# Edge messages of a graph network: weights scaled four ways into PSUM by ScalarE, selections compared with a PSUM row

### What is the reference?

```python
s = s @ W_up_s * inv                                # 32 scalars of a node
v = jnp.einsum('nui,uw->nwi', v, W_up_v) * inv      # 32 vectors of 3 components
h = silu(edge_feats @ A1 + b1)
h = silu(h @ A2 + b2)
w0, w1, w2, w3 = jnp.split(h @ A3, 4, axis=1)       # 4 x 32 weights of an edge
ss, vs = s[sender], v[sender]
y_s, y_v = edge_attrs[:, :1], edge_attrs[:, 1:4]
out_s0 = ss * y_s * w0
out_s3 = jnp.einsum('eui,ei->eu', vs, y_v) / R3 * w3
out_v1 = ss[:, :, None] * y_v[:, None, :] * w1[:, :, None]
out_v2 = vs * y_s[:, :, None] * w2[:, :, None]
mji = jnp.concatenate([out_s0, out_s3, out_v1..., out_v2...], axis=1)
message = segment_sum(mji, receiver) / 10.0
```

### Which lines change?

ScalarE multiplies the weights of an edge by all four attributes, one instruction per tile and attribute, for two weights at a time, from PSUM into PSUM, in pairs of tiles. VectorE multiplies the gathered rows by these, and adds the three components with one reduction. The selections compare the receivers' places, precomputed once, with a row of 1 to 128 that lies in PSUM, in place of the ring of patterns in SBUF. To have the banks, both perceptron layers share one bank, and the weights and the window sums have two banks each instead of three. The arithmetic that prepares a further round, and which runs only where receivers were missed, goes from VectorE to GpSimd and out of the common path. Layouts of A3 and W_out, and the loads of two small constants (base_turn, iota), follow.

```diff
-        p1_bank, p2_bank = banks[0], banks[1]
-        weight_bank, acc_bank = banks[2:5], banks[5:8]
+        mlp_bank, weight_bank, scaled_bank, acc_bank = banks[0], banks[1:3], banks[3:5], banks[5:7]
+        slot_bank = banks[7][:, 0:P].rearrange("p (j n) -> p j n", j=1)
...
 # TensorE
                     def mlp1(g):
...
-                            pe.wait_ge(e_h1, g)
-                        pe.matmul(p1_bank[:], a1[:, b * P:(b + 1) * P], feats[:, s % 2, :],
+                            pe.wait_ge(e_h2, g)
+                        pe.matmul(mlp_bank[:], a1[:, b * P:(b + 1) * P], feats[:, s % 2, :],
                                   start=True, stop=True).then_inc(e_p1, 1)
...
                     def mlp3(hg):
...
-                        if hg >= 3:
-                            pe.wait_ge(e_msg, hg - 2)
+                        if hg >= 2:
+                            pe.wait_ge(e_scaled, 2 * (hg - 1))
...
                     for g in range(NGROUP):
-                        mlp1(g + 3)
+                        mlp1(g + 2)
+                        mlp3(2 * g + 2)
+                        sum_receivers(2 * g)
                         mlp2(g + 2)
-                        for half in range(2):
-                            mlp3(2 * g + 2 + half)
-                            sum_receivers(2 * g + half)
+                        mlp3(2 * g + 3)
+                        sum_receivers(2 * g + 1)
...
 # ScalarE
-                    def by_scalar_attr(hg):
+                    def by_attributes(pair):
+                        hg, i = divmod(pair, 2)
+                        w = weight_bank[hg % 2][:].rearrange("p (j v r u) -> p j v r u", j=HALF, v=2, r=2)
+                        wy = scaled_bank[i][:].rearrange("p (j v k u) -> p j v k u", j=2, v=2, k=4)
                         act_e.wait_ge(e_w, hg + 1)
-                        if hg >= 2:
-                            act_e.wait_ge(e_msg, hg - 1)
-                        for j in range(HALF):
-                            tile = hg * HALF + j
-                            last = act_e.activation(scaled[:, hg % 2, j].rearrange("p v u -> p (v u)"),
-                                                    weight_bank[hg % 3][:, j * P:j * P + 2 * MUL], ACT.Copy,
-                                                    scale=attr[:, 0, tile:tile + 1])
+                        if pair >= 2:
+                            act_e.wait_ge(e_free, pair - 1)
+                        for j in range(2):
+                            tile = hg * HALF + 2 * i + j
+                            for k in range(4):
+                                last = act_e.activation(wy[:, j, :, k, :], w[:, 2 * i + j, :, min(k, 1), :], ACT.Copy,
+                                                        scale=attr[:, k, tile:tile + 1])
                         last.then_inc(e_scaled, 1)
...
                     for g in range(NGROUP):
-                        by_scalar_attr(2 * g)
-                        silu1(g + 3)
-                        by_scalar_attr(2 * g + 1)
+                        by_attributes(4 * g)
+                        by_attributes(4 * g + 1)
+                        silu1(g + 2)
+                        by_attributes(4 * g + 2)
+                        by_attributes(4 * g + 3)
                         silu2(g + 2)
...
 # VectorE
-                    dve.tensor_tensor(rel[:], dst[:], base_row[:], ALU.subtract).then_inc(e_rel, 1)
+                    dve.tensor_copy(slot_bank[:, 0], iota[:]).then_inc(e_rel, 1)
...
                     def selections(hg):
...
-                        at = ring_place(hg)
-                        dve.tensor_tensor(select[:, hg % 2], patterns[:, at:at + HALF, :],
+                        dve.tensor_tensor(select[:, hg % 2], slot_bank.to_broadcast([P, HALF, P]),
                                           rel[:, hg * HALF:(hg + 1) * HALF].rearrange("p (j n) -> p j n", n=1)
                                           .to_broadcast([P, HALF, P]), ALU.is_equal).then_inc(e_sel, 1)
...
+                    def products(pair):
+                        hg, i = divmod(pair, 2)
+                        tiles = slice(2 * i, 2 * i + 2)
+                        m, along = msg[:, hg % 2, tiles], side[:, hg % 2, tiles]
+                        row = sender[:, hg % 4, tiles].rearrange("p j (k u) -> p j k u", k=4)
+                        wy = scaled_bank[i][:].rearrange("p (j v k u) -> p j v k u", j=2, v=2, k=4)
+                        dve.wait_ge(e_scaled, pair + 1)
+                        dve.tensor_tensor(along, row[:, :, 1:4, :], wy[:, :, 1, 1:4, :], ALU.mult).then_inc(e_side, 1)
+                        dve.tensor_tensor(m[:, :, 0:4], row[:, :, 0:1, :].to_broadcast([P, 2, 4, MUL]), wy[:, :, 0],
+                                          ALU.mult)
+                        dve.tensor_tensor(m[:, :, 4:7], row[:, :, 1:4, :], wy[:, :, 1, 0:1, :].to_broadcast([P, 2, 3, MUL]),
+                                          ALU.mult).then_inc(e_free, 1)
+
                     def messages(hg):
...
                         dve.wait_ge(e_gather[hg % 4], 16 * HALF * (hg // 4 + 1))
-                        dve.tensor_tensor(mine, row[:, :, 1:4, :], side, ALU.mult).then_inc(e_side, 1)
-                        dve.wait_ge(e_scaled, hg + 1)
-                        dve.tensor_tensor(one[:, :, 0], row[:, :, 0], w[:, :, 2], ALU.mult).then_inc(e_plain, 1)
...
-                        dve.tensor_tensor(m[:, :, 7], one[:, :, 1], w[:, :, 3], ALU.mult).then_inc(e_msg, 1)
+                        products(2 * hg)
+                        products(2 * hg + 1)
+                        dve.wait_ge(e_side, 2 * hg + 2)
+                        dve.tensor_reduce(msg[:, hg % 2, :, 7, :], side[:, hg % 2].rearrange("p j k u -> p j u k"),
+                                          mybir.AxisListType.X, ALU.add).then_inc(e_msg, 1)
...
-                    dve.tensor_scalar(dst[:], dst[:], -float(P), None, ALU.add).then_inc(e_rel, 1)
-                    dve.wait_ge(e_rel, 2)
-                    dve.tensor_scalar(wrap[:], dst[:], 0.0, float(TURN), ALU.is_lt, ALU.mult).then_inc(e_rel, 1)
-                    dve.wait_ge(e_rel, 3)
-                    dve.tensor_tensor(dst[:], dst[:], wrap[:], ALU.add).then_inc(e_rel, 1)
-                    dve.wait_ge(e_rel, 4)
...
 # VectorE, ahead of the recurrent steps
+                    dve.tensor_tensor(rel[:], rel[:], base_turn[:], ALU.add).then_inc(s_slot, 1)
+                    dve.wait_ge(s_slot, 1)
+                    dve.tensor_scalar(not_below, rel[:], float(P), -float(P), ALU.is_gt, ALU.mult).then_inc(s_slot, 1)
+                    dve.wait_ge(s_slot, 2)
+                    dve.tensor_tensor(rel[:], rel[:], not_below, ALU.add).then_inc(s_slot, 1)
+                    dve.wait_ge(s_slot, 3)
+                    dve.tensor_tensor(rel[:], rel[:], inside, ALU.mult).then_inc(s_slot, 1)
```

More of the change, by code:

```diff
@@ L65 @@
 WINDOW_OF = {int(tile): i for i, w in enumerate(WINDOWS) for tile in w}
[L66 to L73, removed]
 def build(nc, t):
@@ L92, in build @@
         base_row = sb("base_row", [P, EDGE_TILES])
+        base_turn = sb("base_turn", [P, EDGE_TILES])
+        iota = sb("iota", [P, P])
         src_index = sb("src_index", [P, EDGE_TILES], I32)
@@ L115, in build @@
         acc = shared[:, 0:NODE_TILES * MSG].rearrange("p (n f) -> p n f", f=MSG)
-        ring_flat = shared[:, NODE_TILES * MSG:NODE_TILES * MSG + RING * P]
-        patterns = ring_flat.rearrange("p (r n) -> p r n", n=P)
         banks = [ps(f"bank{i}", [P, 512]) for i in range(8)]
@@ L184, in build @@
             in_rows = pool_of[:, 0:8 * CHUNK].rearrange("p (s n) -> p s n", s=8)
-            w_ih, inside, inside2 = (pool_of[:, (8 + i) * CHUNK:(8 + i) * CHUNK + cols]
-                                     for i, cols in ((0, CHUNK), (1, EDGE_TILES), (3, EDGE_TILES)))
+            w_ih = pool_of[:, 8 * CHUNK:9 * CHUNK]
             seq_index = sb("seq_index", [P, NODE_TILES * STEPS], I32, scope=scope)
@@ L190, in build @@
             dst_int = flat_view(lin_t).bitcast(I32)[:, 0:EDGE_TILES]
+            not_below = flat_view(lin_t)[:, 0:EDGE_TILES]
             count = sb("count", [P, 1], scope=scope)
@@ L202, in build @@
             up = sb("up", [P, 2, 4, P], scope=scope)
+            inside = up[:].rearrange("p s j d -> p (s j d)")[:, 0:EDGE_TILES]
             s_wts, s_idx, s_rest = sem("s_wts"), sem("s_idx"), sem("s_rest")
@@ L211, in build @@
             s_ig, s_fc, s_prep, s_count = sem("s_ig"), sem("s_fc"), sem("s_prep"), sem("s_count")
-            s_split, s_new, s_hi = sem("s_split"), sem("s_new"), sem("s_hi")
+            s_split, s_new, s_hi, s_slot = sem("s_split"), sem("s_new"), sem("s_hi"), sem("s_slot")
             first = 4
@@ L234, in _ @@
                     sp.dma_start(base_row[:], t["base_row"]).then_inc(s_const, 16)
+                    sp.dma_start(base_turn[:], t["base_turn"]).then_inc(s_const, 16)
```

(126 more changed lines are left out.)

### What does the profiler show before the change?

The page is one execution under the profiler, slowest core; times in us unless marked ns, Lnnn a source line. Parts: engine busy times, 40 slices in busy tenths (PEclk is TensorE's granted clock), DMA queues, the critical chain, the costliest instruction groups (busy, mean ns, idle before and its releaser), DMA issues. The chain is left out here.

```text
span 2342.9 us, 30527 instructions
## 1 busy us (share of the span) xinstructions
PE 1972.0 (84%) x10250; PEld 1530.8 (65%) x10250; DVE 1720.8 (73%) x4013; ACT 1021.6 (44%) x2257; POOL 1660.3 (71%) x1672
## 2 busy tenths in 40 slices
PE   6599999999999999998787788878778877878766
PEld 5477778777777787777565555555555555555545
DVE  5477777777777777777677777777777777777767
ACT  3556666666666666665532222322222222223211
POOL 0777777777777777775377777777777777777760
PEclk8799999999999999999899988999999999898989
DMA  8777777777777777775221222222122122121211
GB/s 317 230 226 236 241 225 211 211 210 211 210 211 211 211 211 210 210 211 172 83 54 50 55 52 50 53 54 54 50 55 53 50 54 54 50 54 49 51 40 56
DMA packets 120887, 310.28 MB, mean 132 GB/s; under 512 B 29042, under 2 KB 42460, under 8 KB 120604
## 3 DMA queue, kind: packets, MB, share of 16 engines
q0 software_dynamic: 93264, 273.00, 41.4%
q1 hardware_dynamic: 27468, 35.33, 4.4%
HBM read 288.95 MB, written 19.26 MB: 132 GB/s over the span
## 5 line engine op out<-in xcount | busy, mean ns | idle before, releaser
L664 POOL DMA_INDIRECT sender<-table,src_index x832 | 861.0, 1035 | 290.8 <-issue 290.8
L373 POOL DMA_INDIRECT shared<-gates,seq_index x833 | 788.3, 946 | 306.3 <-issue 251.7
L713 PE MATMUL bank<-msg,select 128*128 128x256 f32 x1664 | 471.8, 433 | 220.1 <-DVE msg L808 166.0
L449 ACT ACTIVATE bank<-bank,bias 128x512 f32<-128x512 f32 (+1 forms) x663 | 416.9, 633 | 369.3 <-PE bank L408 327.2
L396 PE MATMUL bank<-ident,shared 128*128 128x128 f32 x3332 | 453.3, 280 | 98.0 <-DMA shared<-gates,seq_index 79.4
L713 PEld LDWEIGHTS bank<-msg,select 128*128 128x128 f32 x1664 | 335.4, 212 | 297.6 <-issue 245.0
L396 PEld LDWEIGHTS bank<-ident,shared 128*128 128x128 f32 x3332 | 388.2, 143 | 186.9 <-DMA shared<-gates,seq_index 116.3
L739 ACT ACTIVATE h<-bank,b 128x512 f32<-128x512 f32 x104 | 71.5, 687 | 748.6 <-PE bank L679 748.6
L408 PE MATMUL bank<-h_hi,w_lo 128*128 128x512 f32 (+1 forms) x832 | 353.3, 425 | 0.0
L408 PE MATMUL bank<-h_hi,w_hi 128*128 128x512 f32 (+1 forms) x832 | 321.9, 387 | 0.0
L408 PE MATMUL bank<-h_lo,w_hi 128*128 128x512 f32 (+1 forms) x832 | 319.9, 385 | 0.0
(11 more groups left out here) (91 smaller groups left out, 2246.6 us busy)
## 6 DMA issues: line engine op xcount, KB each, us to landing
shared<-gates,seq_index POOLq DMA_INDIRECT x833, 3.7
sender<-table,src_index POOLq DMA_INDIRECT x832, 2.6
gates<-shared SPq DMA_DIRECT2D x49, 256.0 KB, 3.8
feats<-attr_in SPq DMA_DIRECT2D x13, 256.0 KB, 2.7
x<-x_nodes_in SPq DMA_DIRECT2D x12, 256.0 KB, 3.8
table<-up SPq DMA_DIRECT2D x12, 256.0 KB, 2.3
out<-x SPq DMA_DIRECT2D x12, 256.0 KB
shared<-x_t_in SPq DMA_DIRECT2D x3, 704.0 KB, 9.8
```

The costliest lines, as they stand in the source:

```text
L373: pool.indirect_dma_start(out=rows[:, k % SLOTS, j, :], out_offset=None, in_=t["gates"], in_offset=bass.IndirectOffsetOnAxis(ap=seq_index[ ...
L449: act_e.activation(candidate[:, k % 2, 0:width] if gate == 2 else values, values, ACT.Tanh if gate == 2 else ACT.Sigmoid, bias=bias2[:, ga ...
L664: pool.indirect_dma_start(out=sender[:, hg % 4, j, :], out_offset=None, in_=t["table"], in_offset=bass.IndirectOffsetOnAxis(ap=src_index[: ...
L713: last = pe.matmul(acc_bank[i % 3][:, 0:MSG], select[:, hg % 2, j, :], msg[:, hg % 2, j].rearrange("p k u -> p (k u)"), start=(tile in FIR ...
```

### How long did it take before?

| | |
|---|---|
| time, median of 3 runs | 2351.48 us (2349.61 to 2352.31) |
| the profiled execution's own time | 2344.67 us |
| its span in the trace | 2342.9 us |
| busy share of the span: PE, PEld | 84%, 65% |
| DVE | 73% |
| ACT | 44% |
| POOL | 71% |
| mean granted TensorE clock | 0.941 of full speed |

### Faster or slower?

Change in run time: -3.3%.

The changed kernel takes 2272.41 us (median of 8 runs, 2271.1 to 2273.37), the kernel before 2350.86 us beside it (8 runs, 2348.18 to 2352.85). The ratio is 0.9666, with a 95% interval of 0.9656 to 0.9677: 78.4 us, or 3.3%, less.

The account below looks back on a forecast made before the run. The prediction took GpSimd's gathers to bound the edge stage: 75 us less from gathers, about 2 us saved after the loop and as much added ahead, some 5 us given back, about 70 us in sum; 2282 us, range 2265 to 2345.

Parts of the forecast that it names:

- GpSimd bounds the edge stage: Edge stage: GpSimd issues 832 gathers, about 1.335 us per tile, 5.34 us per half-group of four, never waiting for anything else.
- VectorE operations with two SBUF inputs hold the gathers up: Edge loop: gathers take 1035 ns because such operations hold up GpSimd; with one input in PSUM, about 945 ns.
- A gain of 75 us from the gathers: Edge stage: 832 gathers, each 90 ns shorter, take 75 us off the path that sets the end.
- ScalarE has room for four times the scalings: Edge loop: 16 scalings per half-group instead of four, with the silus about 4.1 us, below the gathers' 4.98 us.
- scalings which write PSUM would not overlap: Edge loop, rival: ScalarE needs 5.85 us per half-group, time about 2457 us; chance of a slower kernel 0.16.
- VectorE needs about 4 us of the 4.98: Edge loop: VectorE loses several small operations, gains one reduction; about 4 us per half-group, against 4.98 us of gathers.
- About 2 us leave the path behind the loop, as much comes on ahead of it: Around the edge loop: three VectorE steps after it save about 2 us; added slot arithmetic and loads ahead cost as much.
- Some 5 us given back by the tighter loop: Edge loop: one shared perceptron bank and two weight banks instead of three may give back some 5 us.

### Why was the prediction right?

The time was forecast at 2282 us and came out at 2272.4 us, within the range, and the mechanism is the one that was given. The main cause of the gain is that GpSimd, which bounds the edge stage with 832 gathers of sender rows issued one after the other, is no longer held up by VectorE: the mean gather went from 1035 to 945 ns. Over 832 gathers that is 74.6 us, where the two traces differ by 71.1 us.

- *GpSimd bounds the edge stage.* Right, before and after. Over six kernels, those before and after the change and four between them, the span moved with the gathers' busy time to within 4.3 us, while ScalarE's busy time over the whole kernel went from 1021.6 to 1538.1 us by the change with at most the 2.3 us of new waits below. The mean granted TensorE clock rose as well, from 0.941 to 0.962, but no part of the gain is left for it: from the first to the last gather of the edge stage GpSimd's time fell by 72.3 us, of which the shorter gathers make 74.6, and its idle time did not shrink but grew by 2.3.
- *VectorE operations with two SBUF inputs hold the gathers up.* Right, and shown. The selections are the VectorE comparisons that make the 0/1 matrices for four tiles at once: with the row that they compare with put back in SBUF, and nothing else, the kernel took 2326.9 us and the gathers 1010 ns; with the scaled weights put back, 2307.4 us and 984 ns; with both, 2341.9 us and 1024 ns. The Trainium skill, on the page "SBUF — State Buffer", section "Who interferes with whom", says that a VectorE instruction with two SBUF inputs contends with a GpSimd instruction that reads SBUF, and that the order of issue decides who is blocked; the traces agree in that the two contend and their timing decides, since a gather that starts 0.04 us after a product with the scaled weights in SBUF took 1.12 us, and one that starts 0.01 us after it 0.94. Both of these started behind the product, so by the recorded starts the turn lies a few hundredths of a microsecond after it, and not where the two start together. The same section infers that such an operation would not stall the making of descriptors; here it stalls gathers that take their indices from SBUF, and the measurement decides. Which part of a gather waits, the reading of the indices or another, no run shows.
- *A gain of 75 us from the gathers.* Right: 74.6 us. The forecast took the undisturbed gather from the recurrent stage, 946 ns, whose VectorE operations mostly have a PSUM input; after the change the edge stage has the same 945 ns.
- *ScalarE has room for four times the scalings.* Right: about 4.1 us per half-group of four tiles was forecast, and 16 scalings took 3.35 us and a silu 0.69, together 4.04 us, below the 4.98 us of four gathers. That scalings which write PSUM would not overlap, the way to a slower kernel, did not come about: one started every 0.20 us, although a single one lasts 341 ns.
- *VectorE needs about 4 us of the 4.98.* Right: from 1200 to 2200 us of the changed kernel it was busy for 763.7 us of 1000, which is 3.8 us per half-group.
- *About 2 us leave the path behind the loop, as much comes on ahead of it.* The first half is right: from the last gather to the end 71.1 us became 69.1, and the four kernels between also show 68.6 to 69.1. The second half is open: 3.2 us came on ahead of the first gather, which began at 1157.5 us before and at 1160.7 us after the change, but with the same work ahead of the loop it began anywhere from 1157.6 to 1162.1 us in the four kernels between.
- *Some 5 us given back by the tighter loop.* A little too much: the idle time between gathers grew by 2.3 us, in waits for messages.

The sum of the forecast was about 70 us, and the two traces differ by 71.1. The medians differ by 78.4, as the profiled execution of before was 6.2 us below its median; how the gathers fell in the other executions was not recorded. Neither the forecast nor the page of the profile says which part of the change did more. The selections did: with these alone changed the kernel took 2293.8 us, 55.6 us below the kernel before beside it. In the trace of before, from 1200 us to the end of the loop, 126 of 800 gathers were under a selection 0.05 us after their start, and took 1.39 us on average; that is 126 x 0.45 = 57 us. What the new messages add is the rest: from 2293.8 to 2272.4 us, 21.4 us, which goes with gathers of 945 instead of 972 ns, 22.0 us in all. That the messages were rewritten with fewer VectorE instructions brought by itself little that the runs can show: with all the new code, but its operands in SBUF, 8 us of the gain are left, and the gathers' busy time was 8.8 us below that of before, so even these are time of gathers.

### What carries over to other kernels?

Where GpSimd issues the gathers and the loop goes by them, look at the spread of a gather's duration and not at its mean: most at 0.94 us and some at 1.43 say that another engine holds them, and the timeline says which instruction. Then move one input of that VectorE instruction to PSUM; to move one constant row was worth 55 of the 78 us, and the duration of the VectorE instruction itself did not change. Which instruction to begin with, the timeline says and not the length alone: in the kernel before, from 1200 us to the end of the loop, the selections of 0.68 us cost the gathers under them 57 us, but the first product of the messages, 0.56 us long and also with two SBUF inputs, only 0.4 us over 71 gathers, because 63 of these began within 0.05 us of its start and were not held. An engine with idle time, here ScalarE, can pay for it, and how much it can take is read from a run of its instructions in the timeline, since the durations of single ones overlap.

### What did the runs show of the hardware?

- A held gather ends a fixed time after the VectorE operation that holds it. Of the gathers that started under a selection with two SBUF inputs, at least 0.15 us before its end, the middle eight in ten ended 0.81 to 0.82 us after it (from 1200 us to the end of the loop, 116 gathers in the kernel before, 157 with the selections put back to SBUF alone, 163 with selections and scaled weights put back). An undisturbed gather lasts 0.94 us. From these two numbers, as an estimate, only something in its first 0.13 us waits, and the rest runs freely.
- Less than 0.2 us of the start decides between 0.94 and 1.43 us. In the kernel before, 116 gathers that started 0.06 or 0.07 us after a selection took 1.43 to 1.45 us; 49 that started 0.12 to 0.14 us ahead of one took 0.94 or 0.95 us.
- The contention goes both ways. With the scaled weights in SBUF, the third product of a pair, otherwise 0.35 us long, took 0.38 to 0.41 where the gather started from 0.01 us ahead of it to 0.02 us after it, and there the gather was not held; the four gathers that started 0.04 to 0.08 us after it were held, and the product took 0.34 or 0.35.
